# Gated cross-attention block: the last slot of a chunk reordered, late weights in a tile of their own, transposes in the first waits

## What was changed

1. The raw late weights get a tile `raw_late` that shares its memory with `eT`, which is written later. `out_w_t` has its own part of it, `out_w` keeps x tile 2, and all late loads are issued in one go.
2. In the loop, `down_x(c-1)` moves from the end of chunk c-1 to the first slot of chunk c. In the last slot, `logits(n)` and two query heads move ahead of `turn_keys`, `weigh(i+3)` ahead of `up`, and the streams of ScalarE, VectorE and GpSimd are reordered to suit.
3. 20 + 24 + 20 transposes of the identity, whose results nobody reads, go into TensorE's stream around `wq_mean(0)` and ahead of `keys_values(0)`.
4. In the opening the first query's low parts are made chunk by chunk, and several operations change places.

```diff
         pT = [sb(f"pT_{p}", [P, KT, CH], F32R) for p in "hl"]
+        with nc.sbuf_tensor("raw_late", [P, 2, HEADS, CH], F32) as raw_late:
+            pass
         eT = [sb(f"eT_{p}", [P, HEADS, CH], F32R) for p in "hl"]
...
         raw_q = flat_probs.rearrange("p (f k n) -> p f k n", f=2, k=KC)
-        raw_kv = xb[2][:, 0:2, :].rearrange("p t n -> p (t n)").rearrange("p (k n) -> p k n", k=KC)
-        raw_dn = xb[2][:, 2, :].rearrange("p (k n) -> p k n", k=KC)
-        raw_up = xb[2][:, 3, :]
+        raw_kv = raw_late[:, 0, 2:4, :].rearrange("p t n -> p (t n)").rearrange("p (k n) -> p k n", k=KC)
+        raw_dn = raw_late[:, 1, 2, :].rearrange("p (k n) -> p k n", k=KC)
+        raw_up = raw_late[:, 1, 3, :]
+        raw_ot = [raw_late[:, k // 2, 4 + k % 2, :] for k in range(KC)]
         raw_o = xb[2][:, :, :]
...
-            def load_late(step):
-                if step == 0:
-                    load(raw_dn, lora_down, "dn_in")
-                    load(raw_up, lora_up, "up_in")
-                if step == 1:
-                    sp.wait_ge(s["wkv_ok"], KC)
-                    sp.wait_ge(s["wd_ok"], 1)
-                    sp.wait_ge(s["wup_ok"], 1)
-                    load(raw_o, out_w, "wo_in")
-                if step == 2:
-                    sp.wait_ge(s["wo_ok"], NH)
-                    load(raw_o, out_w_t, "wot_in")
             load(mask_rows[:, :], mask.rearrange("b g k -> (b g) k"), "mask_in")
...
             load(raw_kv, kv_w, "kv_in")
-            sp.dma_start(gates_in[:, 0:1], g_xattn.rearrange("(o n) -> o n", o=1).to_broadcast([P, 1])).then_inc(s["g_in"], 16)
-            sp.dma_start(gates_in[:, 1:2], g_ffn.rearrange("(o n) -> o n", o=1).to_broadcast([P, 1])).then_inc(s["g_in"], 16)
+            def load_late():
+                load(raw_dn, lora_down, "dn_in")
+                load(raw_up, lora_up, "up_in")
+                load(raw_q[:, 1], q_w[:, 1], "q_in1")
+                for j, g in enumerate((g_xattn, g_ffn)):
+                    load(gates_in[:, j:j + 1], g.rearrange("(o n) -> o n", o=1).to_broadcast([P, 1]), "g_in")
+                load(router32[:, :, :], router_w, "rt_in")
+                load(qtab[:, 1], q_table[:, 1], "tab_in1")
+                load(raw_o, out_w, "wo_in")
+                for half in (0, 1):
+                    load(raw_late[:, half, 4:6, :], out_w_t[:, 2 * half:2 * half + 2, :], "wot_in")
...
                 load_tokens(0)
-                load_late(0)
-                load(raw_q[:, 1], q_w[:, 1], "q_in1")
-                load(router32[:, :, :], router_w, "rt_in")
-                load(qtab[:, 1], q_table[:, 1], "tab_in1")
+                load_late()
                 sp.wait_ge(s["x_done"], 2)
-                sp.wait_ge(s["x_odd_done"], 2)
+                sp.wait_ge(s["x_first_done"], 2)
                 load_dims(1)
...
                         load_mask(b, group)
-                        if c == 0:
-                            load_late(1)
                         sp.wait_ge(s["c_done"], 2 * b + 2)
...
                         load_dims(c + 2)
-                        if c == 0:
-                            load_late(2)
                     elif c + 2 < N:
...
                     if c == 0:
-                        sp.wait_ge(s["wod_full"], 1)
+                        sp.wait_ge(s["wo_ok"], NH)
                     else:
...
             pool.drain().then_inc(s["const_ok"], 1)
-            x_low(0, 0, (0, 2))
+            x_low(0, 0, (2, 3))
...
                 query(2)
-                x_low(1, 1, (2, 3))
+                x_low(1, 1, (2,))
                 query(3)
-                ln1_scale(1, 0)
-                ln1_scale(1, 1)
+                x_low(1, 1, (3,))
                 normalize(2)
...
                 normalize(3)
+                ln1_scale(1, 0)
+                ln1_scale(1, 1)
+                query(5)
                 ctx_low(1, False)
                 ctx_scale(1)
-                query(5)
+                normalize(4)
                 query(6)
-                normalize(4)
                 query(7)
...
                     if not last:
+                        ln1_scale(c + 1, 0)
+                        ln1_scale(c + 1, 1)
                         query(n + 1)
-                        ln1_scale(c + 1, 0)
                     ln2_scale(c - 1, 1)
                     if not last:
-                        ln1_scale(c + 1, 1)
+                        normalize(n)
                         query(n + 2)
-                        normalize(n)
                         query(n + 3)
...
                 act.wait_ge(s[full], at)
+                if i == 2:
+                    act.wait_ge(s["wkv_ok"], KC)
+                    act.wait_ge(s["wd_ok"], 1)
+                    act.wait_ge(s["wup_ok"], 1)
                 if i >= HEADS:
...
-            x_high(0, 0, range(KC))
-            wq_high(0)
+            for k in range(KC):
+                x_high(0, 0, (k,))
+                wq_high(0, (k,))
...
                 swap_halves(3)
+                down_up_high()
                 exps(2)
+                q_high(3)
                 e_high(1, "pv_full", 2)
-                q_high(3)
-                down_up_high()
                 swap_halves(4)
...
                 e_high(2, "pv_full", 3)
+                out_high()
+                exps(4)
                 tp_high(3)
+                q_high(5)
                 ctx_high(1, False)
-                exps(4)
-                q_high(5)
                 swap_halves(6)
...
                 e_high(3, "pv_full", 4)
-                k_high(1, kT[1][0][:, :])
-                out_high()
                 q_high(6)
                 swap_halves(7)
+                k_high(1, kT[1][0][:, :])
                 out_down_high()
...
                     tp_high(i)
-                    if not last:
-                        x_high(c + 1, (c + 1) % 2, (0, 1))
                     q_high(i + 3)
+                    if not last:
+                        x_high(c + 1, (c + 1) % 2, range(KC))
                     exps(i + 1)
-                    if not last:
-                        x_high(c + 1, (c + 1) % 2, (2, 3))
                     e_high(i, "pv_full", i + 1)
...
                         q_high(n)
-                    exps(i + 3)
                     if odd:
                         y_high(c // 2)
+                    exps(i + 3)
                     if not last:
...
                     affine(c - 1, 0)
-                    affine(c - 1, 1)
-                    e_high(i + 2, "pv_full", i + 3)
                     if odd:
                         router_exp(c // 2)
-                    if keys_next(c):
-                        v_high(u, v[u % 2][0])
+                    e_high(i + 2, "pv_full", i + 3)
+                    affine(c - 1, 1)
...
                     if keys_next(c):
+                        v_high(u, v[u % 2][0])
+                    if not last:
+                        q_high(n + 1)
+                        exps(n)
+                    if keys_next(c):
                         k_high(u, kT[u % 2][0][:, :])
                     if not last:
-                        q_high(n + 1)
                         swap_halves(n + 2)
...
                     affine(c - 1, 3)
-                    if not last:
-                        exps(n)
                     e_high(i + 3, "pv_full", i + 4)
...
             dve.wait_ge(s["rms_ok"], 2)
-            for k in (1, 3):
+            centre_wq(0)
+            for k in (0, 1):
                 dve.wait_ge(s["x_hi"], k + 1)
-                low(xT[0][1][:, k, :], xraw[:, k, :], xT[0][0][:, k, :], "x_odd_done")
-            centre_wq(0)
-            wq_low(0)
+                low(xT[0][1][:, k, :], xraw[:, k, :], xT[0][0][:, k, :], "x_first_done")
+                wq_low(0, (k,))
+            wq_low(0, (2, 3))
...
+                ctx_stats(0, True)
                 wkv_low()
-                ctx_stats(0, True)
                 q_cos(0)
+                ln1(0, 0)
                 mask_bias(0)
-                ln1(0, 0)
+                ln1(0, 1)
                 keys_rope(0)
                 q_low(0)
+                k_low(0, kT[0][1][:, :], kT[0][0][:, :])
                 v_low(0, v[0][1], v[0][0])
-                k_low(0, kT[0][1][:, :], kT[0][0][:, :])
-                ln1(0, 1)
                 q_cos(1)
+                minima(0)
                 centre_down()
-                minima(0)
+                q_low(1)
                 centre_wq(1)
-                q_low(1)
                 inverses(0)
...
                 tp_low(1)
-                ln1(1, 0)
                 q_low(2)
...
                 minima(2)
-                e_low(1)
-                ln1(1, 1)
+                down_up_low()
                 inverses(2)
                 q_low(3)
-                down_up_low()
+                e_low(1)
+                ln1(1, 0)
                 q_cos(4)
...
                 e_low(2)
-                ctx_stats(1, False)
+                ln1(1, 1)
```

(152 more changed lines are left out.)

## The computation

```python
# x, ctx: 4 x 1024 x 512; mask: 4 x 1024; 4 query heads of 128, one key/value head; 8 experts of rank 16, top 2
def xattn(x, mem, mask, rms, q_w, kv_w, out_w):
    xn, mn = rmsnorm(x, rms), rmsnorm(mem, rms)
    q = rope(einsum('BTD,NDH->BTNH', xn, q_w), S + arange(T)) * 128 ** -0.5
    k, v = einsum('BSD,cKDH->cBSKH', mn, kv_w)
    k = rope(k, arange(S))
    p = softmax(where(mask, q @ k, FILL))
    return einsum('BTNH,NHD->BTD', p @ v, out_w)

def ffn(x, router_w, down, up):
    gates = top2_softmax(x[:, 0] @ router_w.T)
    return x + einsum('bler,ehr,be->blh', x @ down.T, up, gates)

x = x + tanh(g_xattn) * xattn(layernorm(x), ctx, mask, ...)
x = x + tanh(g_ffn) * ffn(layernorm(x), ...)
```

## The kernel as it stood

| | before |
|---|---|
| median of 3 runs | 489.62 us (488.25 to 491.68) |
| profiled execution: time / span | 489.04 / 487.3 us |
| TensorE (PE) matmul busy | 424.0 us, 87% |
| VectorE (DVE) busy | 305.3 us, 63% |
| ScalarE (ACT) busy | 238.8 us, 49% |
| GpSimd (POOL) busy | 250.0 us, 51% |
| mean granted TensorE clock | 0.928 |
| DMA | 36.32 MB, mean 75 GB/s |

### Its profile

One profiled execution on the slowest core, in us unless ns is written; L12 is line 12 of the kernel. 1 busy time (PEld: TensorE's weight loads), 2 busy tenths in 40 slices (PEclk: granted clock), 3 DMA queues, 4 the chain that ended last, 5 costly groups with the idle time before them and its releaser, 6 DMA issues. The chain is left out here.

```text
span 487.3 us, 6670 instructions
## 1 busy us (share of the span) xinstructions
PE 424.0 (87%) x2113; PEld 354.5 (73%) x2113; DVE 305.3 (63%) x806; ACT 238.8 (49%) x569; POOL 250.0 (51%) x391
## 2 busy tenths in 40 slices
PE   3769797399979997999979997999989999978793
PEld 2658675388768886888768886887778888857582
DVE  3796774346576667756495759566485687571643
ACT  2456573254536456555556545536546466342202
POOL 3447676235536584675456566554557547122111
PEclk9797898599899998999999998999889999996897
DMA  7910322222004240222013320420012002000102
GB/s 242 401 74 1 111 87 86 87 87 86 1 1 153 73 140 8 87 87 88 0 44 129 112 87 1 173 83 4 1 76 98 1 1 87 1 1 1 72 15 93
DMA packets 11451, 36.32 MB, mean 75 GB/s; under 512 B 2320, under 2 KB 2320, under 8 KB 11152
## 3 DMA queue, kind: packets, MB, share of 16 engines
q1 hardware_dynamic: 11408, 35.81, 20.6%
HBM read 27.42 MB, written 8.39 MB: 73 GB/s over the span
## 5 line engine op out<-in xcount | busy, mean ns | idle before, releaser
L458 POOL TENSOR_SCALAR probs<-probs,lrec 128x256 f32<-128x256 f32 x128 | 61.5, 499 | 64.3 <-DVE lrec L1039 64.3
L656 ACT ACTIVATE probs<-probs,lmin 128x256 f32<-128x256 f32 x128 | 63.6, 498 | 48.1 <-DVE lmin L1033 48.0
L549 ACT ACTIVATE pT_h<-tp 128x512 fp32r<-128x512 f32 x64 | 34.7, 595 | 59.1 <-PE tp L1266 58.9
L1297 PE MATMUL qb<-xT_h,wq_h 128*128 128x512 f32 x120 | 51.7, 431 | 7.3 <-DVE wq_l L819 5.1
L819 DVE TENSOR_TENSOR pT_l<-tp,pT_h 128x512 fp32r<-128x512 f32 x64 | 41.1, 685 | 22.9 <-ACT pT_h L549 22.8
L1033 DVE CUSTOM_DVE_ANT_0 probs<-lg,bias,rs 128x256 f32<-128x256 f32 x128 | 54.3, 478 | 1.2 <-PE lg L1256 1.1
L356 POOL TENSOR_TENSOR xT_l<-xraw,xT_h 128x512 fp32r<-128x512 f32 x30 | 41.3, 1400 | 23.8 <-ACT xT_h L549 23.8
L405 POOL TENSOR_TENSOR q_swap<-q_swap,qtab 128x512 f32<-128x512 f32 x32 | 41.8, 1305 | 21.5 <-ACT q_swap L549 21.5
L1297 PE MATMUL qb<-xT_l,wq_h 128*128 128x512 f32 x120 | 50.1, 417 | 0.0
L1297 PE MATMUL qb<-xT_h,wq_l 128*128 128x512 f32 x120 | 49.9, 416 | 0.0
L549 ACT ACTIVATE q_swap<-qb 64x512 f32<-64x512 f32 x60 | 35.6, 593 | 24.9 <-PE qb L1297 23.8
(11 more groups left out here) (212 smaller groups left out, 1122.8 us busy)
## 6 DMA issues: line engine op xcount, KB each, us to landing
xraw<-in_x_dim_dram SPq DMA_DIRECT2D x16, 512.0 KB, 4.8
x<-in_x_tok_dram SPq DMA_DIRECT2D x16, 512.0 KB, 4.8
out_dram<-x SPq DMA_DIRECT2D x14, 512.0 KB, 2.6
xraw<-in_ctx_dim_dram SPq DMA_DIRECT2D x3, 512.0 KB, 3.7
xraw<-in_ctx_tok_dram SPq DMA_DIRECT2D x3, 512.0 KB, 4.5
probs<-in_q_w_dram SPq DMA_DIRECT2D x2, 512.0 KB, 7.9
ktab<-in_k_table_dram SPq DMA_DIRECT2D x4, 256.0 KB, 4.8
qtab<-in_q_table_dram SPq DMA_DIRECT2D x2, 512.0 KB, 9.7
```

What stands on the lines that cost most here:

```text
L458: pool.tensor_scalar(p, p, lrec[:, i % 2, qt:qt + 1], 1.0, ALU.mult, ALU.mult)\
L549: act.activation(dst, src, ACT.Copy, scale=scale).then_inc(s[done], 1)
L656: act.activation(p, p, ACT.Exp, bias=lmin[:, i % 2, qt:qt + 1], scale=-1.0, accum_out=lsum[:, i % 2, qt:qt + 1]).then_inc(s["ex_done"], 1)
L1297: last = pe.matmul(q_bank(n)[:, :], wq[p][:, k, h * HD:(h + 1) * HD], xT[home][q][:, k, :], start=(k == 0 and j == 0), stop=(k == KC - 1 a ...
```

## On the chip

The edit cost 3.2% of the run time.

The changed kernel took 505.39 us (median of 4 runs, 505.21 to 505.87) against 489.74 us for the kernel before, measured with it (4 runs, 488.25 to 491.68): ratio 1.0319, 95% interval 1.0282 to 1.0356. It is slower by 3.2%, where 466 us was forecast. The profiled execution took 505.22 us, span 503.5 us, mean granted clock 0.937.

What follows compares the result with a forecast made beforehand. TensorE was taken to bound the kernel, so its idle time and the slow clock after it count. 489.6 - 8.8 (out_w_t wait) - 3 (slow products) - 0 (transposes) - 12 (loop) = 466 us, range 457 to 478.

Steps and rivals of the forecast that it cites:

- the term of -12 us for the loop: Loop over chunks: the 19.7 us of waits for k_rot, yT_l and dT_l should mostly close; 12 us net gain taken.
- Some waits will open elsewhere: Loop: x part of down and four x casts now precede a slot's logits and exponentials; how much wait returns most open.
- its slower case: Transposes run slowly outside waits (15.3 us), later x cast starves next chunk's queries, loop gains nothing: 496 us; slower by over 1% 0.02.
- 11.8 us (8.8 + 3): Opening: out_w_t in its own tile removes the 8.8 us wait, and some 3 us of slow-clock products around it.
- The net of 0 for the transposes: Opening: first 44 transposes, 10.5 us, mostly fit existing waits; about 2 us sticking out returned by a full-clock first query.

## Review

### Why the prediction was wrong

466 us was forecast (457 to 478), as 489.6 - 8.8 - 3 - 0 - 12, and 505.4 us was measured, 3.2% slower than before.

**Main cause.** The new order of the operations in the last slot of each chunk (a chunk has four slots, one for each head), above all on the engines other than TensorE. With the last slot alone put back in all four streams, and every other part of the change kept, the kernel took 464.2 us (ratio to before 0.949, 0.944 to 0.955) instead of 505.4 (1.032): the new last slot costs 41 us, and the rest of the change is worth 24 us less than before. With TensorE's order left as changed and only seven operations moved on the three other engines, the kernel took 476.4 us (0.974), so 29 of the 41 us lie in the order of those engines. Inside the slot the change put the next head's logits work (the query's low part `q_low(n+1)`, `minima(n)`, `exps(n)`) ahead of the operations that free product banks: `swap_halves(n+2)` and `q_cos(n+2)` for the bank in which a query is formed, and the addition `final(c-1, 0)` for the bank of `up`. The logits work hangs on a chain that passes between three engines (the last residual and its statistics on VectorE, `ln1_scale` and `query(n+1)` on GpSimd, the high part on ScalarE, the low part on VectorE). In chunk 1 a query that was complete at 133.3 us was read from 140.4 us on, and TensorE stood 5.95 us ahead of the next one; so it did in chunks 1, 3 and 5, and 5.2 us in chunk 6.

**The step that failed** is the term of -12 us for the loop, whose place the traces fill with +21.6 (24.1 in the last slots, -1.2 in the other slots of chunks 1 to 6, -1.3 in chunk 7 and the end). It rested on "The new order puts a query, the next logits and the last weighing ahead of what waited for k_rot and dT_l. These should mostly close". It is true of those waits: k_rot, yT_l and dT_l had cost 19.7 us in the loop and cost 4.5 afterwards. But it names products alone, which is TensorE's stream. The other three streams were rewritten in the same slot, and where their new order put an operation that must wait ahead of one that frees a bank, new waits of 24.3 us for the query bank, of 5.7 us for `final` (8.8 with the 3.2 at the end, where dT_l's 3.9 had stood) and of 2.9 us for v_l came up. "Some waits will open elsewhere" was said, but it named the x casts in the first slot, and how much of the 19.7 us would return, which makes 12 net, was a guess without a row for it. That an engine does not step over a waiting instruction is what a trace shows, that of the run with the bank read early and GpSimd's query first: VectorE idle 3.73 us ahead of `e_low(i+3)`, with `final(c-1, 0)` behind it, whose product had been complete before the wait began. The Trainium skill, page "Perfetto Trace Analysis", section "Tensor Engine Instruction (MATMUL, LD_WEIGHTS)", says of ScalarE, VectorE and GpSimd that they are strict FIFOs; the trace agrees.

**The waits overlapped, so the list did not price them.** With the query bank read early and GpSimd's query first, the 24.3 us wait was gone, and the kernel took 498.9 us (ratio 1.026, 1.021 to 1.032), 6.5 us less than the changed kernel and only about 3 by the ratios to before, since TensorE then waited 23.2 us for `final`. With the finals early as well it took 476.4 us. With the bank read early on ScalarE and VectorE but GpSimd's order left, it was even slower than the changed kernel, 513.0 us. Why that one was slower, rather than equal, is not settled: its wait for final is 14.9 us longer and its wait for the bank 14.2 us shorter, v_l took 5.4 us instead of 2.9, and TensorE was busy 4.7 us longer with the same products (436.6 against 431.9). The 12 us between 476.4 us and 464.2 us lie in the main outside the last slots, which take 85.8 and 85.6 us in the two traces: 7.9 us are in the first slots, where the x part of down waits for the last two finals, which in the 476.4 us kernel VectorE still has behind `e_low(i+3)`. That is read from the traces; putting those two ahead of it was not tried. The finals moved alone, with the bank still read late, were not tried.

**The x part of down** was the suspect of the forecast ("the x part of down and the four x casts now stand ahead of the logits") and of its slower case. Put back at the end of the chunk on TensorE it made the changed kernel 7.2 us slower (512.6 us, ratio 1.055 against 1.032). It was not the cause, and its move helps.

**The opening** was to give 11.8 us (8.8 + 3) and gave 3.0: with the new opening and the old loop the kernel took 484.5 us against 487.5 (ratio 0.994, 0.989 to 0.999). The wait of 8.79 us for out_w_t did go. But TensorE now waits 5.9 us for the low part of the second context, cT_l, and 3.2 us for the second keys, kT_l: 9.1 us in the same stretch. Neither stands among the waits of before. All waits ahead of the loop together fell from 30.1 to 19.6 us, and the transposes added 9.3 us of work. The step that failed here was to take the whole of a wait as gain without asking what would be the last thing to arrive next. In the changed trace ScalarE makes the high part of that context after `out_high`, `exps(4)` and `q_high(5)`, and GpSimd the low part after `query(5)`. That this order is what makes it late is argued from the trace and was not tried.

**The transposes** were priced at 0.24 us each, from eight at the slow clock. The first 20 took 0.21 each, the other 44 0.12 (24 in 2.78 us), 9.3 us in all. The first query came at 11.9 us instead of 15.7, but its low parts were made chunk by chunk in the same change. The net of 0 for the transposes is neither shown nor refuted, since they were not taken out by themselves.

**What was right.** That TensorE's waits in the loop can be closed by reordering: the new opening with the old loop takes 484.5 us (ratio 0.994), and with the new first three slots and the x part of down moved too 464.2 us (0.949). That is 20 us, or 22 by the ratios, more than the 12 us forecast for the loop. In that run the first three slots of chunks 1 to 6 take 211.2 us with six x parts of 2.8 us in them, so 194.4 us without, against 201.6 before; all of these 7.2 us are in the third slots, where three waits of 1.1 us for yT_l are gone. The last slots, in the old order, take 85.6 us against 93.5 before without the x part. Which of the moves brings that was not taken apart.

### What to carry to other kernels

When a change reorders a hand-scheduled pipeline, read every in-order stream, not the bounding engine's alone: for each bank or buffer, ask which operation frees it, and what now stands ahead of that operation and waits. Work that is early in priority but late in readiness must not be put ahead of work that frees something. And a wait taken from the list is worth only the distance to the next one that ends in the same slot: here 24.3 us of waiting taken out gave 3 to 6.5 us.

### What the runs showed of the hardware

The granted clock falls in such a wait and the products behind it pay. Stretches of the changed kernel around the wait from 136.55 to 142.50 us (length, busy time of PE, PEld, DVE, ACT and POOL with instructions, granted clock, DMA share, GB/s):

```profile
133.00:138.00 5.00, 3.33 (x14) 2.17 (x12) 2.46 (x5) 0.63 (x1) 3.34 (x4) 1.00 0.00 0
138.00:143.00 5.00, 0.50 (x1) 0.50 (x2) 3.16 (x12) 3.94 (x11) 2.29 (x7) 0.71 0.00 0
143.00:148.00 5.00, 5.00 (x15) 3.90 (x14) 2.61 (x4) 2.39 (x5) 3.63 (x5) 0.61 0.16 65
```

The 12 products of a query took 5.03 us there and 2.94 us elsewhere, so a wait of 5.95 us cost 8.0 us. Two starts lie 0.43 us apart in it and 0.23 us after it, which are the levels of 1.2 and 2.4 GHz. The Trainium skill, page "TensorE: Matmul & The Clock Gate", section "Wait — 56ns, not 53.3ns?", gives 426.7 ns and 215.7 ns for 512 columns; the slow one agrees, and the fast one is some 15 ns longer in this kernel. Shorter waits did not always bring it: in the run with the bank read early, a wait of 2.69 us was followed by a query of 4.57 us in one chunk, and one of 2.71 us by a query of 3.02 us in another. Why they differ is not shown.
